# A mixture-of-experts stage with split fp32 products in the mixer output and output projection, and expert outputs by channel

### Which function is being tuned?

```python
# x: (B, L, D) = (8, 128, 512); 8 experts, 2 per token; fp32
h = layernorm(x)
xc = causal_depthwise_conv3(h) + dw_bias
xc = silu(xc @ pw_w.T + pw_b)
x1 = h + xc
logits = x1 @ router_w.T + router_b
top_v, top_i = top_k(logits, 2)
rw = sum(one_hot(top_i, 8) * softmax(top_v)[..., None], axis=-2)
ye = silu(einsum('bsd,eod->bseo', x1, expert_w) + expert_b)      # all 8 experts for every token
combined = einsum('bse,bseo->bso', rw, ye)
moe_out = combined @ out_w.T + out_b
h2 = norm_w * (x1 + moe_out) / sqrt(mean((x1 + moe_out)**2) + 1e-6)
ff = gelu(h2 @ ff_down_w.T + ff_down_b)
out = x + h2 + ff @ ff_up_w.T + ff_up_b
```

### What does the change do?

From its third batch on the mixer's output product takes three fp32r passes on split parts. ScalarE rounds them, VectorE takes the rest of the weights and GpSimd the rest of `u`, in between the parts of expert weights. ScalarE also takes the normalisation, the copy of the turned tiles and the first tap of the convolution, and the first half of the convolution is issued among the last batches, so that the pointwise product (still fp32) can start before the last batch is turned. The router product has 8 expert rows by 512 tokens instead of 128 tokens by 8; its scores are turned to tokens for the top-2 choice, the routing weights are turned back, written to DRAM, and loaded again for each expert, broadcast to all partitions. Expert outputs have channels on partitions, so that the silu takes the bias and no sum has to be turned; VectorE multiplies by the routing row and adds. The loop over experts is unrolled. The output projection takes three split passes. The squares are summed in single columns per token, rooted there and spread again by a matmul; `h2` is turned back by TensorE and added by VectorE apart from the up projection.

The core of the diff (removed lines stand in the kernel above and are left out here):

```diff
+            def load_expert(e):
+                sp.wait_ge(ew_lo_out, 2 * e)
+                sp.dma_start(ew_raw[:], w["ew"][e]).then_inc(ew_in, 16)
+            def load_route(e):
+                if e >= 2:
+                    sp.wait_ge(weighed, 2 * NT * (e - 1))
+                sp.dma_start(late[:, e % 2].rearrange("p (b l) -> p b l", l=L),
+                             r_scratch.rearrange("(e b) l -> e b l", e=E)[e].partition_broadcast(P)).then_inc(route_in[e % 2], 16)
+            load_expert(1)
+            load_expert(2)
...
+            sp.dma_start(ow[:], w["ow"]).then_inc(ow_in, 16)
+            sp.wait_ge(lg_out, ROUTE_TURNED)
+            sp.dma_start(r_scratch, route_t).then_inc(stored, 16)
+            sp.wait_ge(stored, 16)
+            for e in range(E):
...
+            def rest_of_output(b):
+                pool.wait_ge(u_hi_out, b - 1)
+                nc.gpsimd.tensor_tensor(u_lo[:, b % 2], u[:, :, batch(b)], u_hi[:, b % 2].bitcast(F32),
+                                        ALU.subtract).then_inc(u_lo_out, 1)
+            for b in range(2, B):
+                rest_of_output(b)
+                if 3 <= b < 3 + 4:
+                    rest_of_expert((b - 3) // 2, (b - 3) % 2)
...
+            nc.gpsimd.memset(h_t, 0.0).then_inc(padded, 1)
+            for e in range(2, E):
+                for half in range(2):
+                    rest_of_expert(e, half)
+                if e == 2:
+                    for b in range(B):
+                        nc.gpsimd.tensor_tensor(xres[:, b, :], xres[:, b, :], fub[:], ALU.add).then_inc(padded, 1)
+            pool.wait_ge(ew_hi_out, E + 1)
+            nc.gpsimd.tensor_tensor(ow_lo, ow[:], ow_hi.bitcast(F32), ALU.subtract).then_inc(ew_lo_out, 1)
...
+            def round_output(b):
+                if b >= 4:
+                    act.wait_ge(made, b - 1)
+                nc.scalar.copy(u_hi[:, b % 2], u[:, :, batch(b)]).then_inc(u_hi_out, 1)
...
+            def normalise(b):
+                act.wait_ge(chain, var_no(b))
+                nc.scalar.activation(rstd[:, b:b + 1], rstd[:, b:b + 1], ACT.Sqrt).then_inc(rooted, 1)
+                act.wait_ge(chain, scaled_no(b))
+                if b >= 2:
+                    act.wait_ge(turned, b - 1)
+                nc.scalar.activation(xn[:, b % 2], xres[:, b, :], ACT.Identity, bias=shift_by[:, b:b + 1],
+                                     scale=rstd[:, b:b + 1]).then_inc(rooted, 1)
+            def take_turned(b):
+                act.wait_ge(turned, b + 1)
+                nc.scalar.copy(xf_t[:, :, b, K3 - 1:], tp[:, b % 2, :].rearrange("p (k l) -> p k l", k=KC)).then_inc(copied, 1)
+            def start_convolution(n):
+                k, cols = tile_of(n)
+                if n in (0, KC):
+                    act.wait_ge(copied, BG * (n // KC + 1))
+                    act.wait_ge(w_in, WEIGHTS)
+                    act.wait_ge(made, BG * (n // KC + 1))
+                nc.scalar.activation(by_batch(conv[:, k, cols]), xf_t[:, k, BG * (n // KC):BG * (n // KC) + BG, K3 - 1:],
+                                     ACT.Identity, bias=dwb[:, k:k + 1], scale=dw[:, k, K3 - 1:K3]).then_inc(first_tap, 1)
...
+            for c in range(DT):
+                nc.scalar.copy(wo_hi[:, c], rows[:, c]).then_inc(w_hi_out, 1)
+                if c in (3, 5):
+                    round_output(2 + c // 5)
+            for b in range(B):
+                if 2 <= b and b + 2 < B:
+                    round_output(b + 2)
+                normalise(b)
+                if b >= 1:
+                    take_turned(b - 1)
+                if b == 1 or b == 4:
+                    round_expert(b // 4)
+                if b == 4:
+                    start_convolution(0)
+                if b == 5:
+                    for n in range(1, KC):
+                        start_convolution(n)
+            take_turned(B - 1)
+            for n in range(KC, NT):
+                start_convolution(n)
+            for n in range(KC):
+                silu_pointwise(n)
+            for n in range(KC):
+                round_x1(n)
+                silu_pointwise(KC + n)
+            for n in range(KC, NT):
+                round_x1(n)
...
+            def silu_expert(e, n):
+                i = NT * e + n
+                act.wait_ge(made, expert_no(i))
+                if i >= ACTS:
+                    act.wait_ge(weighed, 2 * (i - ACTS + 1))
+                nc.scalar.activation(act_e[:, i % ACTS], ps[:, i % 4, :], ACT.Silu, bias=eb[:, e, n % KC:n % KC + 1])\
+                    .then_inc(act_out, 1)
+            def round_combined(n):
+                k, cols = tile_of(n)
+                act.wait_ge(weighed, 2 * (UNITS - NT + n + 1))
+                nc.scalar.copy(y_hi[:, k, cols], h_t[:, k, cols]).then_inc(y_hi_out, 1)
+            for e in range(E):
+                for n in range(NT):
+                    silu_expert(e, n)
+                    if n == 1 and 1 <= e and e + 1 < E:
+                        round_expert(e + 1)
+                    if n == 1 and e == E - 1:
+                        act.wait_ge(ow_in, 16)
+                        act.wait_ge(made, expert_no(NT * (E - 1) - 1))
+                        nc.scalar.copy(ow_hi, ow[:]).then_inc(ew_hi_out, 1)
+                    if e == E - 1 and n >= 1:
+                        round_combined(n - 1)
+            round_combined(NT - 1)
             for g in range(G):
+                act.wait_ge(dstep, 10 + 3 * g)
+                nc.scalar.activation(rms[:, g], rms[:, g], ACT.Sqrt).then_inc(astep, 1)
             for g in range(G):
                 act.wait_ge(fd_made, g + 1)
...
+            def rest_of_weights(c):
+                dve.wait_ge(w_hi_out, c + 1)
+                dve.tensor_tensor(wo_lo[:, c], rows[:, c], wo_hi[:, c].bitcast(F32), ALU.subtract).then_inc(wo_lo_out, 1)
+            for c in range(5):
+                rest_of_weights(c)
             for b in range(B):
...
+            dve.wait_ge(padded, CLEARED)
+            def weigh_expert(e, n):
+                i = NT * e + n
+                k, cols = tile_of(n)
+                if n == 0:
+                    dve.wait_ge(route_in[e % 2], 16 * (e // 2 + 1))
+                dve.wait_ge(act_out, i + 1)
+                dve.tensor_tensor(act_e[:, i % ACTS], act_e[:, i % ACTS], late[:, e % 2, cols], ALU.mult).then_inc(weighed, 1)
+                dve.wait_ge(weighed, 2 * i + 1)
+                dve.tensor_tensor(h_t[:, k, cols], h_t[:, k, cols], act_e[:, i % ACTS], ALU.add).then_inc(weighed, 1)
+            def rest_of_combined(n):
+                k, cols = tile_of(n)
+                dve.wait_ge(y_hi_out, n + 1)
+                dve.tensor_tensor(y_lo[:, k, cols], h_t[:, k, cols], y_hi[:, k, cols].bitcast(F32), ALU.subtract)\
+                   .then_inc(comb_lo_out, 1)
+            for e in range(E):
...
+            rest_of_combined(NT - 1)
+            def root_of_squares(g):
+                dve.wait_ge(ss_made, g + 1)
+                dve.tensor_scalar(rms[:, g], ps[:, 4 + g, 0:BG], 1.0 / D, RMS_EPS, ALU.mult, ALU.add).then_inc(dstep, 1)
+                dve.wait_ge(astep, 2 + g)
+                dve.reciprocal(rms[:, g], rms[:, g]).then_inc(dstep, 1)
+                dve.wait_ge(dstep, 11 + 3 * g)
+                dve.tensor_tensor(diag[:, g], ident[:].unsqueeze(1).to_broadcast([P, BG, L]),
+                                  rms[:, g].unsqueeze(2).to_broadcast([P, BG, L]), ALU.mult).then_inc(dstep, 1)
...
+            def add_rows(b):
+                dve.wait_ge(turned, B + 2 + b + 1)
+                dve.wait_ge(padded, BIASED)
+                dve.tensor_tensor(xres[:, b, :], xres[:, b, :], tp[:, b % 2, :], ALU.add).then_inc(added, 1)
+            def finish(b):
+                dve.wait_ge(f_made, b + 1)
+                dve.wait_ge(added, b + 1)
+                dve.tensor_tensor(xres[:, b, :], xres[:, b, :], ps[:, 2 + b % 4, :], ALU.add).then_inc(fin_out, 1)
+            for n in range(NT - 1):
+                add_output(n)
+            root_of_squares(0)
+            add_output(NT - 1)
+            scale_group(0)
+            root_of_squares(1)
+            add_rows(0)
+            add_rows(1)
             scale_group(1)
+            add_rows(2)
+            add_rows(3)
+            for b in range(BG):
+                finish(b)
+                add_rows(b + BG)
+            for b in range(BG, B):
...
+            def three(out, w_hi, w_lo, x_hi, x_lo, first, final):
+                pe.matmul(out, w_hi, x_hi, start=first, stop=False)
+                pe.matmul(out, w_hi, x_lo, start=False, stop=False)
+                return pe.matmul(out, w_lo, x_hi, start=False, stop=final)
+            WHOLE = 2
             for b in range(B):
                 if b >= 4:
+                    pe.wait_ge(chain, added_no(b - 4))
+                if b == WHOLE:
+                    pe.wait_ge(wo_lo_out, DT)
+                if b >= WHOLE:
+                    pe.wait_ge(u_lo_out, b - 1)
```

(211 more changed lines are left out.)

267 lines of the change are left out of this document (103 added, 164 removed).

### What did one profiled run look like?

One profiled execution on the slowest core, in us unless ns is written; L12 is line 12 of the kernel. 1 busy time (PEld: TensorE's weight loads), 2 busy tenths in 40 slices (PEclk: granted clock), 3 DMA queues, 4 the chain that ended last, 5 costly groups with the idle time before them and its releaser, 6 DMA issues. The chain is left out here.

```text
span 2094.0 us, 42033 instructions
## 1 busy us (share of the span) xinstructions
PE 1977.4 (94%) x15591; PEld 1421.2 (68%) x15591; DVE 1421.4 (68%) x1472; ACT 897.2 (43%) x1287; POOL 1183.4 (57%) x847
## 2 busy tenths in 40 slices
PE   6989999999999999999998879899999999899999
PEld 5867777777777777777765468555655554388874
DVE  4126767667666766666667827399999994746654
ACT  4124444444444444444434634466676651133310
POOL 4126666666666666666657711299989982321200
PEclk9999999999999999999998999999999999999999
DMA  5545555555555555555553220400040003012101
GB/s 188 160 136 172 163 175 172 163 173 155 174 160 178 163 170 172 165 170 161 163 169 109 79 63 1 113 11 1 1 121 1 1 27 100 0 46 70 55 1 41
DMA packets 180470, 227.38 MB, mean 109 GB/s; under 512 B 21456, under 2 KB 111824, under 8 KB 174128
## 3 DMA queue, kind: packets, MB, share of 16 engines
q1 hardware_dynamic: 180272, 224.68, 35.0%
HBM read 151.07 MB, written 73.53 MB: 107 GB/s over the span
## 5 line engine op out<-in xcount | busy, mean ns | idle before, releaser
L503 POOL TENSOR_TENSOR a_half<-a_pt 128x1024 f32<-128x1024 f32 x128 | 307.1, 2399 | 341.6 <-ACT a_pt L570 332.2
L570 ACT ACTIVATE a_pt<-a_shift 128x2048 f32<-128x2048 f32 x128 | 245.1, 1915 | 475.0 <-PE a_o L886 371.5
L684 DVE TENSOR_TENSOR a_shift<-a_s,a_neg_rows 128x2048 f32<-128x2048 f32 x113 | 259.0, 2292 | 170.5 <-ACT a_neg_rows L587 170.5
L671 DVE TENSOR_REDUCE a_top<-a_s 128x128 f32<-128x2048 f32 x113 | 258.7, 2290 | 47.0 <-PE a_s L839 47.0
L798 PE MATMUL a_pj<-l_x_hi,l_w_hi 128*128 128x512 f32 x448 | 198.8, 444 | 0.0
L1273 POOL TENSOR_TENSOR s_even_drive<-s_du,l_rows 128x512 f32<-128x512 f32 x128 | 163.1, 1274 | 62.8 <-DMA s_c_row<-bc_scratch 60.8
L494 POOL TENSOR_TENSOR l_x_lo<-a_raw,l_x_hi 128x512 fp32r<-128x512 f32 x120 | 153.2, 1277 | 72.5 <-ACT l_x_hi L557 72.5
L798 PE MATMUL a_pj<-l_w_hi,l_x_hi 128*128 128x512 f32 x448 | 185.0, 413 | 0.0
L1281 POOL TENSOR_TENSOR s_odd_seen<-s_odd_state,s_c_row 128x512 f32<-128x512 f32 x128 | 162.6, 1271 | 34.7 <-PE s_ps L1488 15.1
L1473 PEld LDWEIGHTS s_ps<-s_diag,s_du_t 128*128 128x128 f32 x1024 | 135.8, 194 | 62.0 <-issue 62.0
L800 PE MATMUL a_pj<-l_x_lo,l_w_hi 128*128 128x512 f32 x448 | 177.1, 395 | 0.4 <-issue 0.3
(11 more groups left out here) (243 smaller groups left out, 3986.5 us busy)
## 6 DMA issues: line engine op xcount, KB each, us to landing
kv_scratch<-a_k_new SPq DMA_DIRECT2D x128, 256.0 KB, 2.5
kv_scratch<-a_v_new SPq DMA_DIRECT2D x128, 256.0 KB, 3.7
a_stack<-kv_scratch SPq DMA_DIRECT2D x512, 64.0 KB, 2.4
a_v<-kv_scratch SPq DMA_DIRECT2D x32, 1024.0 KB, 6.1
a_raw<-in_ctx SPq DMA_DIRECT2D x120, 256.0 KB, 3.4
a_q_stack<-q_scratch SPq DMA_DIRECT2D x128, 64.0 KB, 2.0
s_c_row<-bc_scratch SPq DMA_DIRECT2D x32, 256.0 KB, 6.0
e_ew_raw<-in_ew SPq DMA_DIRECT2D x8, 1024.0 KB, 4.8
```

The lines of the kernel that those rows point to most:

```text
L503: nc.gpsimd.tensor_tensor(half[:], w[:, 0:2], w[:, 2:4], ALU.add).then_inc(halved, 1)
L570: nc.scalar.activation(pt_head(g, p), shift[:].rearrange("p (i n) -> p i n", n=BANK), ACT.Exp).then_inc(exped, 1)
L671: dve.tensor_reduce(top[:], s_ps[:].rearrange("p i n -> p (i n)").rearrange("p (k q) -> p q k", q=L), AX.X, ALU.max).then_inc(blocked, 1)
L684: dve.tensor_tensor(shift[:].rearrange("p (k q) -> p k q", q=L), s_ps[:].rearrange("p i n -> p (i n)").rearrange("p (k q) -> p k q", q=L), ...
```

### How fast was the old version?

| what | value |
|---|---|
| time, median of 3 runs | 2098.45 us (2097.26 to 2100.43) |
| profiled execution, its own time | 2095.96 us |
| profiled execution, span | 2094.0 us |
| TensorE busy | 1977.4 us (94%) |
| VectorE busy | 1421.4 us (68%) |
| GpSimd busy | 1183.4 us (57%) |
| ScalarE busy | 897.2 us (43%) |
| first matmul of `experts` (line 1821) | 1740.77 us from the start of the span |
| mean granted TensorE clock | 0.982 |

### Faster or slower?

Change in run time: -1.4%.

The changed kernel takes 2069.84 us (2067.73 to 2072.47, 4 runs) against 2099.09 us before on the same chip: ratio 0.9862, 95% interval 0.9845 to 0.9879, 29 us less. Measured again later it took 2070.84 us against 2099.78 us (0.9856, 0.9832 to 0.9879). Two profiled executions of it span 2069.0 and 2072.4 us.

The account below looks back on a forecast made before the run. TensorE was taken to bound the stage, by its passes and a few hand-over gaps. Terms: 8 - 5 + 5.5 + 2 + 5 - 1 + 9 + 5.5 + 7.5 = 36.5 us less, thus 2062 us, range 2050 to 2076.

Parts of the forecast that it names:

- The first hand-over: Before the pointwise product: the 8 us gap goes, less about 2.5 us waiting for late convolution, leaving 5.5 us.
- The 2.5 us wait: Pointwise product: its second half waits about 2.5 us for the late convolution.
- The better clock: After the gap before the pointwise product closes: 2 us more gained from a better clock.
- The second hand-over: Between last expert product and output projection: the 9 us go, as nothing is turned.
- three split passes: Mixer output and output projection: 0.69 us against 0.86 for one fp32 product, saving 0.17 us a product.
- The projection: Output projection: splitting its 32 products saves 5.5 us.
- The router: Router: eight row products cost 6.9 us for 10.8 plus a wait, 5 us gained.
- the 1 us of loss: Experts: first routing row needs some 20 us, five buffers cover about 24; 1 us of loss added.
- Eight us of cheaper passes: Mixer output: splitting saves 8 us on its 48 products, part of which stalls may return.
- The forecast's 5 us: Mixer output: about 5 us of stalls behind GpSimd when the second expert's weights come in.
- The term that was off: After the projection: 36.6 us become 29 without wide reciprocals and with turns for fp32 identity products, 7.5 us less.
- The prediction's other terms: All terms before the tail after the projection: 8 - 5 + 5.5 + 2 + 5 - 1 + 9 + 5.5 us.

### Why was the prediction right, and which term was off?

**What made the kernel faster.** The prediction had 2062 us, between 2050 and 2076, and 36.5 us less than before; measured were 2069.8 us and 29 us less. The experts' stage went from 353.2 to 324.2 us, and 16.6 of these 29 us are two hand-overs on TensorE that closed: 7.6 us between the mixer's output product and the pointwise product, and 9.0 us between the last expert product and the output projection. The prediction had 9 us for the second, as measured; for the first it had 8, of which it took 2.5 off again for a late second half of the convolution.

**The first hand-over.** With the whole convolution issued after the last batch, and the rest as changed, the stage took 14 to 15 us more: 11.6 us in which TensorE only turned the last batch, 2.7 us of lower clock in the pointwise products, and 1.7 us behind the projection, less the 0.4 us that the turn takes in any case and some tenths in the batches. So the place of the convolution decides whether the gap is there. That the first half of the pointwise product needs only the first four batches isn't new: before the change too it waited for that half alone, and three of its four tiles were convolved among the batches. New is that ScalarE takes the normalisation, the copies and the first tap from VectorE, that the fourth tile is convolved ahead of the last batch's norm as well, and that the first pointwise tile stands ahead of the last turn. Which of these was needed wasn't tried. The 2.5 us wait that was forecast for the second half didn't come: VectorE's eight convolution steps took 0.74 us each (5.89 us) while TensorE worked on the first half. Before the change these steps averaged 1.29 us. The better clock, forecast at 2 us, gave 1.6 (29.5 to 27.9 us for the pointwise products).

**The second hand-over.** With the projection made to wait for both halves of the tokens the stage took 5 to 6 us more. That is the part owed to halves; that the other 3 to 4 us of the 9 are the turns of the sum, which by-channel outputs make needless, is argued from the trace of before and not tested.

**The cheaper products.** The prediction priced three split passes at 0.69 us against 0.86 us for one fp32 product. The projection shows it: 25.7 instead of 31.0 us, 5.3 where 5.5 was said. The router was given 5 us with its wait; its products gave 3.8 (10.8 to 7.0 us), and 1.5 us more are the wait that closed. The expert products kept their time, 175.6 and 175.2 us; the 1 us of loss for the routing row's way through DRAM didn't show, since VectorE's first weighting waited 5.9 us for it but TensorE never did.

**The mixer output.** Eight us of cheaper passes were expected to be cut to 3 by stalls behind GpSimd; 1.8 were left. TensorE waited 4.6 us for the rest of a batch, which stood on GpSimd behind the second expert's weights, and then lost about 1.8 us at the lower clock. The forecast's 5 us had the wait and not the clock. With that expert's weights rounded two batches later and their rest taken behind the last batch's, the whole stretch to the pointwise product fell from 56.4 and 57.6 us to 49.95, and the kernel took 2061.1 us. With the split undone altogether that stretch was 58.7 us and the stage only 1.4 to 2.6 us longer than with the change, though the timed runs leave up to about 10 us open. From 58.7 to 49.95 are 8.8 us, so once nothing waits the split gives the 8 us at which its passes were priced.

**The term that was off** is the last: "After the projection 36.6 us remain to 2094.0 ... I estimate 29, 7.5 us less." It counts 36.6 us from 2057.41, but the chain of waits leaves TensorE there for VectorE with only 24 of the 32 projection products done. The other eight ran beside it until 2064.10, and so did the first wide reciprocal (2058.91 to 2062.2). The true tail was 29.9 us, so 6.7 us of the gain were counted that no shorter tail could give. The tail after is 32.1 us and not 29. From the last projection product to the down product it went from 4.8 to 7.1 us: 32 single-column products (16 for each half, two records each) stand where eight wide ones had stood, and the 16 of the second half take 5.55 us behind the last projection tile (4.18 in the second execution). The down product behind them ran at a low clock and took 1.6 us more. What follows it became 1.7 us shorter, with turns in place of the fp32 identity products; that part of the estimate had the right sign. Windows of the changed kernel over the second half's squares and the down product (us, busy time of PE, PEld, DVE, ACT and POOL with counts, PEclk, DMA share, GB/s):

```profile
2037.00:2044.00 7.00, 6.29 (x35) 5.51 (x33) 4.04 (x6) 0.00 (x0) 0.00 (x0) 0.72 0.01 2
2044.00:2049.00 5.00, 5.00 (x10) 2.19 (x10) 1.03 (x3) 1.49 (x2) 0.00 (x0) 0.71 0.00 0
```

The down product's eight records take 5.04 us here and 3.44 at the full clock. With the squares summed wide and the first root taken earlier, the same windows show

```profile
2034.00:2041.00 7.00, 4.86 (x12) 1.62 (x11) 6.88 (x10) 0.02 (x1) 0.00 (x0) 1.00 0.00 0
2041.00:2045.00 4.00, 3.97 (x16) 2.01 (x14) 3.36 (x2) 2.58 (x3) 0.00 (x0) 1.00 0.00 0
```

and the tail is 29.9 us, the stage 3 to 4 us shorter, in spite of two reciprocals of 3.35 us. TensorE stood still for 2.1 of these 7 us and kept its clock, so the short wait ahead of the squares (1.5 us) doesn't by itself explain the low clock of the changed kernel. How much of the 3 to 4 us is owed to the squares and how much to the earlier root stays open.

The prediction's other terms add up to 29.0 us and measured 31.2; the tail took 2.2 of them back. That their sum without the last term equals the 29 us measured is luck: the missing stall at the convolution and the missing loss at the routing row happen to pay for the longer tail.

### What carries over to other kernels?

A hand-over between two phases costs what the last tile needs on every engine, and the low clock behind it; closing two of them gave 16.6 us here, the cheaper products of router and projection 9.1. Work that another engine does for a later phase shouldn't stand in its queue ahead of work that the matmuls wait for: moving one expert's split made the stage 8 to 9 us shorter. When a stretch's length is read from a chain of waits, count the instructions in it: where the chain moves to another engine, the first engine may still be at work.

### What did the runs show of the hardware?

VectorE's step of the convolution (two SBUF inputs, 128x512 fp32) takes 0.74 to 0.75 us alone and two to six times that beside GpSimd. In the kernel before, timeline rows at the gap show 1.64 us each beside GpSimd's additions. At an earlier batch the first step of two took 4.90 us beside the rest of an expert's weights (4.58 us on GpSimd) and the second, with GpSimd done, 0.75. After the change the eight steps of the second half run alone:

```profile
1801.60 7.41 POOL L1619 TENSOR_TENSOR l_xres<-l_xres,e_act_e 128x512 f32<-128x512 f32 x5 [16.40 <-DVE e_xn L102]
1803.18 3.30 DVE L1696 SCALAR_TENSOR_TENSOR l_u<-e_xfT,e_dw,l_u 128x512 f32<-128x512 f32 x2
```

```profile
1780.62 4.58 POOL L1611 TENSOR_TENSOR l_w_lo<-e_ew_raw,l_w_hi 128x2048 fp32r<-128x2048 f32 x1 [17.38 <-ACT l_w_hi L1635]
1780.85 5.68 DVE L1696 SCALAR_TENSOR_TENSOR l_u<-e_xfT,e_dw,l_u 128x512 f32<-128x512 f32 x2
```

```profile
1806.59 5.89 DVE L1796 SCALAR_TENSOR_TENSOR l_u<-e_xfT,e_dw,l_u 128x512 f32<-128x512 f32 x8 [3.28 <-ACT l_u L1711]
```

The Trainium skill, GPSIMD Engine Reference, section 1 (Specifications), says that GpSimd shares its SBUF interfaces with VectorE and contends with VectorE instructions that have two SBUF inputs; by that the trace agrees, and that section gives no size.

TensorE's records can say busy while its clock is low: 6.29 of 7 us were busy with single-column squares at a mean granted clock of 0.72, between the levels of 1.2 and 2.4 GHz. With the wide squares a stretch with 4.86 of 7 us busy was granted 1.00. A split pass took 0.43 us at the lower level and 0.23 at the upper. The Trainium skill, TensorE: Matmul & The Clock Gate, Part 1, has the array throttled by default and released by activity; the rows of the kernel with the whole convolution behind the last batch agree with it: the granted clock was 0.67 over the 11.6 us gap, and the pointwise products behind it took 30.6 instead of 27.9 us at 0.91.
